# A two-layer graph network on one core: preparation and output in four parts, placing products behind the next window's ranks, layer 1 without loops

### What is the reference?

```python
h = relu(layernorm(x))
# layer 0: a message for each edge, mean at its destination, a norm
m = relu(concat(h[src], edge_attr) @ W1 + b1) @ W2 + b2
s = segment_sum(m, dst) / max(deg, 1) + h
x = x + gamma * normalised(s) + beta
h = relu(layernorm(x))
# layer 1: attention without a maximum, four heads of 16
q, k, v = h[src] @ Wq, h[dst] @ Wk, h[dst] @ Wv
e = exp(clip(sum_over_head(q * k), -10, 10))
x = x + segment_sum(e / (segment_sum(e, src)[src] + 1e-8) * v, src)
```

### Which lines change?

Four parts of tiles (12, 12, 12 and 13) replace the whole in `prepare` and `finish`: loads of x, the norm, the square root and the store of the result are done part by part, the count of sampled destinations comes ahead of the norm, and the node ids of the first two gather blocks are loaded in `prepare`. In `layer0` the 35 `places` products of a window are no longer spread over its nine groups of sums but stand between the second and the third chunk of ranks of the next window; their one-hots get two buffers; the last window's stand behind its own ranks. The loops of the windows end two windows earlier. In `layer1` the loops of four engines become straight code. `OH`, `OHv` and `RK` are indexed by the window's parity wherever they are used.

```diff
+PARTS = [(0, 12), (12, 24), (24, 36), (36, NT)]
...
-PAIR = 12 * PER
+PAIR = 2 * PER
...
         @block.sync
+            for c, (a, e) in enumerate(PARTS):
+                whole = min(e, NT - 1)
+                sp.dma_start(t["x"][:, a:whole, :], x[a * P:whole * P, :].rearrange("(t p) f -> p t f", p=P)).then_inc(s_x[c], 16)
+                if c == 0:
+                    sp.dma_start(si[:, :], sampled).then_inc(s_s, 16)
             sp.wait_ge(s_xz, 1)
-            sp.dma_start(t["x"][:, 0:NT - 1, :], x[0:(NT - 1) * P, :].rearrange("(t p) f -> p t f", p=P)).then_inc(s_x, 16)
-            sp.dma_start(t["x"][0:LAST, NT - 1, :], x[(NT - 1) * P:N_NODES, :]).then_inc(s_x, 16)
-            sp.dma_start(si[:, :], sampled).then_inc(s_s, 16)
+            sp.dma_start(t["x"][0:LAST, NT - 1, :], x[(NT - 1) * P:N_NODES, :]).then_inc(s_x[-1], 16)
+            for m in range(2):
+                sp.dma_start(t["block_ids"][m][:, :], src[P * WT * m:P * WT * (m + 1)].rearrange("(p k) -> p k", k=WT)).then_inc(t["ids_in"][m], 16)
...
-            act.wait_ge(s_h, 4)
-            act.activation(st[:, 2, :], st[:, 1, :], ACT.Sqrt, bias=t["eps"][:, 0:1], scale=1.0 / F).then_inc(s_sqrt, 1)
+
+            def root(c):
+                a, e = PARTS[c]
+                act.wait_ge(s_h, 5 * c + 4)
+                act.activation(st[:, 2, a:e], st[:, 1, a:e], ACT.Sqrt, bias=t["eps"][:, 0:1], scale=1.0 / F).then_inc(s_sqrt, 1)
+
+            root(0)
             act.wait_ge(s_c, 1)
             for g in range(NA + 1):
+                if g in (1, 4, 7):
+                    root(g // 3 + 1)
...
-            v.wait_ge(s_x, 32)
-            layer_norm(v, link, t["x"], t["h"], sq, st, s_h, s_sqrt, 1)
-            v.tensor_scalar(t["h"][:, 0:NT, :], t["h"][:, 0:NT, :], 0.0, None, ALU.max).then_inc(s_h, 1)
-
             v.wait_ge(s_s, 16)
             link(v.tensor_copy(sf[:, :], si[:, :]))
             link(v.tensor_tensor(under[:, :, :], sf[:, :].rearrange("p (a n) -> p a n", a=1).to_broadcast([P, NT, HEADS_PER]),
                                  t["first"][:, :].rearrange("p (t a) -> p t a", a=1).to_broadcast([P, NT, HEADS_PER]), ALU.is_lt))
             v.tensor_reduce(below[:, :], under[:, :, :], AX.X, ALU.add).then_inc(s_b, 1)
+            for c, (a, e) in enumerate(PARTS):
+                v.wait_ge(s_x[c], 32 if e == NT else 16)
+                layer_norm(v, link, t["x"], t["h"], sq, st, s_h, s_sqrt, c + 1, a, e)
+                v.tensor_scalar(t["h"][:, a:e, :], t["h"][:, a:e, :], 0.0, None, ALU.max).then_inc(s_h, 1)
...
             pe.wait_ge(s_c, 1)
-            pe.wait_ge(s_h, 5)
+            pe.wait_ge(s_b, 1)
+            pe.matmul(pc[:, :], t["ones"][:, 0:1], below[:, :], start=True, stop=True).then_inc(s_pc, 1)
             pe.wait_ge(s_w, 16 * 13)
             for g in range(NA + 1):
+                if g in (0, 3, 6, 9):
+                    pe.wait_ge(s_h, 5 * (g // 3 + 1))
-            pe.wait_ge(s_b, 1)
-            pe.matmul(pc[:, :], t["ones"][:, 0:1], below[:, :], start=True, stop=True).then_inc(s_pc, 1)
...
+
+
+def layer_norm(v, link, x, y, sq, st, s_h, s_sqrt, roots, a=0, e=NT):
+
+    full = [P, e - a, F]
+    b = lambda c: c.rearrange("p (t a) -> p t a", a=1).to_broadcast(full)
+    link(v.tensor_reduce(st[:, 0, a:e], x[:, a:e, :], AX.X, ALU.add))
+    link(v.tensor_scalar(st[:, 0, a:e], st[:, 0, a:e], 1.0 / F, None, ALU.mult))
+    link(v.tensor_tensor(y[:, a:e, :], x[:, a:e, :], b(st[:, 0, a:e]), ALU.subtract))
+    link(v.tensor_tensor(sq[:, a:e, :], y[:, a:e, :], y[:, a:e, :], ALU.mult))
+    v.tensor_reduce(st[:, 1, a:e], sq[:, a:e, :], AX.X, ALU.add).then_inc(s_h, 4)
     v.wait_ge(s_sqrt, roots)
-    link(v.reciprocal(st[:, 0, :], st[:, 2, :]))
-    link(v.tensor_tensor(y[:, 0:NT, :], y[:, 0:NT, :], b(st[:, 0, :]), ALU.mult))
+    link(v.reciprocal(st[:, 0, a:e], st[:, 2, a:e]))
+    link(v.tensor_tensor(y[:, a:e, :], y[:, a:e, :], b(st[:, 0, a:e]), ALU.mult))
...
-        block_ids = [sb(f"block_ids{n}", [P, WT], I32) for n in range(2)]
+        block_ids, s_bi = t["block_ids"], t["ids_in"]
-        OH = sb("bin_onehots", [P, WT, NT], BF16)
-        OHv = sb("bin_places", [P, WT, 2, NT], BF16)
+        OH = [sb(f"bin_onehots{n}", [P, WT, NT], BF16) for n in range(2)]
+        OHv = [sb(f"bin_places{n}", [P, WT, 2, NT], BF16) for n in range(2)]
-        RK = sb("rank_onehots", [P, WT, P], BF16)
+        RK = [sb(f"rank_onehots{n}", [P, WT, P], BF16) for n in range(2)]
...
-            for m in range(2):
-                block_ids_in(m)
...
             def window(n, s):
                 counts(n)
+                if not (isinstance(n, int) and n == 0):
+                    placed(n - 1)
+                if isinstance(n, int) and n == NT - 1:
+                    placed(n)
                 for g in range(NGR):
                     relu(n, s, g)
-                placed(n)
 
             for n in range(3):
                 window(n, n % 2)
-            with act.Fori(0, (NT - 3) // 2) as o:
+            with act.Fori(0, (NT - 5) // 2) as o:
                 window(o * 2 + 3, 1)
                 window(o * 2 + 4, 0)
+            for n in range(NT - 2, NT):
+                window(n, n % 2)
...
@@ -466,31 +485,30 @@
                 pe.wait_ge(s_cp, n + 1)
                 apart(pe, t)
                 for c in range(NC):
                     a, m = at_chunk[c], RC[c]
+                    if c == 2 and not first:
+                        placing(n - 1, 1 - s)
                     if not (first and c < 2):
                         pe.wait_ge(s_sel, n * NC + (c - 1))
-                    pe.matmul(prk[c % 2][:, 0:m * NT], upperb[:, :], OH[:, a:a + m, :], start=True, stop=False, skip_group_check=True)
-                    pe.matmul(prk[c % 2][:, 0:m * NT], nearer[:, :], OH[:, a:a + m, :], start=False, stop=False, skip_group_check=True)
+                    pe.matmul(prk[c % 2][:, 0:m * NT], upperb[:, :], OH[s][:, a:a + m, :], start=True, stop=False, skip_group_check=True)
+                    pe.matmul(prk[c % 2][:, 0:m * NT], nearer[:, :], OH[s][:, a:a + m, :], start=False, stop=False, skip_group_check=True)
                     for k in range(m):
                         last = pe.matmul(prk[c % 2][:, k * NT:k * NT + NT], t["idb"][0:WT, a + k:a + k + 1].to_broadcast([WT, P]), cnt[:, :],
                                          start=False, stop=(k == m - 1), skip_group_check=True)
                     last.then_inc(s_rk, 1)
 
-            def placing(n, g):
-                if g == 0:
-                    pe.wait_ge(s_rdy, n + 1)
-                    if not (isinstance(n, int) and n == 0):
-                        pe.wait_ge(s_row, n)
-                for k in range(g * QT, g * QT + tiles(g)):
-                    last = pe.matmul(ppl[:, :], OHv[:, k, :, :].rearrange("p c n -> p (c n)"), RK[:, k, :], start=(k == 0), stop=(k == WT - 1),
-                                     skip_group_check=True)
-                if g == NGR - 1:
-                    last.then_inc(s_pl, 1)
+            def placing(n, s):
+                pe.wait_ge(s_rdy, n + 1)
+                if not (isinstance(n, int) and n == 0):
+                    pe.wait_ge(s_row, n)
+                for k in range(WT):
+                    last = pe.matmul(ppl[:, :], OHv[s][:, k, :, :].rearrange("p c n -> p (c n)"), RK[s][:, k, :], start=(k == 0), stop=(k == WT - 1))
+                last.then_inc(s_pl, 1)
 
...
             def window(n, s, half):
                 bring(n, s)
+                if isinstance(n, int) and n == NT - 1:
+                    placing(n, s)
                 for g in range(NGR):
                     sums(n, s, half, g)
                     if g:
-                        placing(n, g - 1)
                         add(n, g - 1)
-                placing(n, NGR - 1)
                 add(n, NGR - 1)
 
             pe.wait_ge(s_c, 1)
             for n in range(3):
                 window(n, n % 2, n // 2)
-            with pe.Fori(0, (NT - 3) // 2) as o:
+            with pe.Fori(0, (NT - 5) // 2) as o:
                 window(o * 2 + 3, 1, o + 1)
                 window(o * 2 + 4, 0, o + 2)
+            for n in range(NT - 2, NT):
+                window(n, n % 2, n // 2)
...
-            def onehots(n):
-                if not (isinstance(n, int) and n == 0):
-                    v.wait_ge(s_pl, n)
+            def onehots(n, s):
+                if not (isinstance(n, int) and n < 2):
+                    v.wait_ge(s_pl, n - 1)
                 for a, m in PIECES:
-                    last = v.tensor_tensor(OH[:, a:a + m, :], wide(bins[:, a:a + m], m, NT), tall(t["rowb"][:, 0:NT], m, NT), ALU.is_equal)
+                    last = v.tensor_tensor(OH[s][:, a:a + m, :], wide(bins[:, a:a + m], m, NT), tall(t["rowb"][:, 0:NT], m, NT), ALU.is_equal)
                 last.then_inc(s_oh, 1)
...
                 decode(n, s, half)
-                onehots(n)
-                choose(n)
+                onehots(n, s)
+                choose(n, s)
```

(53 more changed lines are left out.)

### What does the profiler show before the change?

One profiled execution on the slowest core, in us unless ns is written; L12 is line 12 of the kernel. 1 busy time (PEld: TensorE's weight loads), 2 busy tenths in 40 slices (PEclk: granted clock), 3 DMA queues, 4 the chain that ended last, 5 costly groups with the idle time before them and its releaser, 6 DMA issues. The chain is left out here.

```text
span 3622.0 us, 80596 instructions
## 1 busy us (share of the span) xinstructions
PE 2361.1 (65%) x28686; PEld 1969.6 (54%) x28686; DVE 2691.1 (74%) x7882; ACT 818.5 (23%) x2133; POOL 2326.7 (64%) x2318
## 2 busy tenths in 40 slices
PE   4246665555556666555566666568888888888885
PEld 3134444434344444434444545368878887888884
DVE  5347776666667777666777774788988988889996
ACT  1001111101011111110111111234444444444442
POOL 1777777777777777777777750046656665666664
PEclk9867666666667676666666775589999999999998
DMA  3356555555556555555655550034434444444432
GB/s 71 91 142 153 131 129 128 129 128 129 129 136 151 137 129 129 129 128 128 154 141 129 131 133 1 0 116 142 141 130 143 141 142 131 141 141 143 142 135 86
DMA packets 174896, 451.90 MB, mean 125 GB/s; under 512 B 78204, under 2 KB 86172, under 8 KB 156460
## 3 DMA queue, kind: packets, MB, share of 16 engines
q1 hardware_dynamic: 116552, 393.72, 37.5%
q0 software_dynamic: 51712, 53.25, 7.4%
q10 hardware_dynamic: 6372, 1.41, 0.2%
HBM read 383.50 MB, written 64.73 MB: 124 GB/s over the span
## 5 line engine op out<-in xcount | busy, mean ns | idle before, releaser
L406 POOL DMA_INDIRECT gathered<-a_table,block_ids x1612 | 1586.0, 984 | 560.0 <-issue 491.3
L1064 POOL TENSOR_TENSOR messages<-messages 128x476 f32<-128x476 f32 x343 | 336.7, 982 | 564.8 <-DVE messages L1109 564.8
L597 DVE TENSOR_TENSOR messages<-messages 128x256 f32<-128x256 f32 (+1 forms) x441 | 184.3, 418 | 499.6 <-ACT messages L446 487.1
L445 ACT ACTIVATE messages<-before_relu 128x256 f32<-128x256 f32 (+1 forms) x441 | 167.6, 380 | 1529.0 <-PE before_relu L505 1526.9
L505 PE MATMUL before_relu<-rows_of_a,identity_f 128*128 128x256 f32 (+1 forms) x882 | 322.9, 454 | 258.8 <-DMA rows_of_a<-a_rows_by_edge 258.8
L988 PE MATMUL kv_up<-qkv_parts,gathers 128*128 128x128 bf16 x7203 | 461.5, 220 | 0.0
L1067 POOL TENSOR_TENSOR messages<-messages 128x476 f32<-128x476 f32 x343 | 398.9, 1163 | 62.1 <-POOL messages L1064 62.1
L988 PEld LDWEIGHTS kv_up<-qkv_parts,gathers 128*128 128x128 bf16 x7203 | 410.7, 98 | 0.0
L1025 ACT COPY scatter<-scatter_turned 128x896 bf16<-128x896 bf16 x343 | 310.9, 907 | 365.0 <-PE scatter_turned L975 365.0
L1084 DVE TENSOR_SCALAR gathers<-id_rows_spread,iota_part_from 128x1792 bf16<-128x1792 bf16 x343 | 384.8, 1122 | 4.6 <-DMA id_rows_spread<-id_rows 4.6
L997 PE MATMUL sums<-messages,scatter 128*128 128x204 bf16 x2401 | 278.1, 254 | 166.3 <-POOL messages L1067 166.3
(11 more groups left out here) (176 smaller groups left out, 3610.2 us busy)
## 6 DMA issues: line engine op xcount, KB each, us to landing
id_rows_spread<-id_rows SPq DMA_DIRECT2D x343, 448.0 KB, 3.6
edges_turned<-edge SPq DMA_DIRECT2D x196, 560.0 KB
rows_of_a<-a_rows_by_edge SPq DMA_DIRECT2D x49, 1120.0 KB
a_rows_by_edge<-gathered SPq DMA_DIRECT2D x44, 1120.0 KB, 4.3
gathered<-a_table,block_ids POOLq DMA_INDIRECT x1612
qkv_table<-qkv_parts SPq DMA_DIRECT2D x50, 144.0 KB, 3.5
a_rows_by_edge<-gathered SPq DMA_DIRECT2D x4, 576.0 KB, 2.8
a_table<-a_rows SPq DMA_DIRECT2D x13, 128.0 KB, 2.0
```

Of the source, the lines that this page charges most:

```text
L406: pool.indirect_dma_start(GB[s][:, k * F:k * F + F], None, atable, bass.IndirectOffsetOnAxis(block_ids[s][:, k:k + 1], 0)).then_inc(s_gb[s ...
L1064: pool.tensor_tensor(m[:, :, 1, :], m[:, :, 0, :], top[:, :, 0, :], ALU.subtract).then_inc(s_r1, 1)
```

### How fast was the old version?

| what | value |
|---|---|
| median of three runs | 3619.94 us |
| the profiled execution: its own time, its span | 3623.79 us, 3622.0 us |
| busy share: TensorE, its weight loads, VectorE, ScalarE, GpSimd | 65%, 54%, 74%, 23%, 64% |
| mean granted TensorE clock | 0.786 of full speed |
| gathers of layer 0 on GpSimd (line 406), 1612 | 1586.0 us busy, 491.3 us idle before them (issue) |
| first and last gather start | 71.0 us, 2147.2 us |
| products of the edge features' rows (line 505), idle until rows arrive | 258.8 us, 23 times |
| `places` products (line 490) in layer 0 | 1715, 35 in each window |

### Faster or slower?

The edit cost 3.1% of the run time.

The kernel became slower: 3734.38 us, median of three runs (3730.8 to 3734.54), against 3619.94 us before; the ratio is 1.031 with a 95% interval of 1.0287 to 1.0334. The profiled execution has a span of 3729.0 us against 3622.0 us, 107 us more.

The account below looks back on a forecast made before the run. Layer 0 was taken to hang first on GpSimd's gathers, then on the windows, layer 1 on its four engines together. Preparation 17, windows 7, layer 1 17 and output 4 sum to 45 us: 3575 us, range 3557 to 3590.

Parts of the forecast that it names:

- The preparation's term: Preparation: norm in parts and sampled count first let TensorE start its table near 17.5 us, not 33.0; 17 us gained.
- the gathers begin near 54 us, 17 us, all kept, as their pace doesn't change: Layer 0's GpSimd gathers: begin near 54 instead of 70.95 us, the whole 17 us kept since their pace doesn't change.
- windows run back to back are 3 to 4 us shorter, three of them, less 4 us for the last: 7 us: Layer 0's last windows: places products move into TensorE's 5.43 us gap; some 11 us saved, about 4 lost, net 7 us.
- two turns of layer 1's loop cost 8 us each, with the entry 17 us: Layer 1: sums lie 11.4 us apart at a turn against 3.43 us steadily; straight code saves 17 us.
- the output in parts gives 4 us: Output: a 10 us store starts at 3612; in parts only the last quarter is left, saving 4 us.
- The strongest way to the other side: Straight code of twice the length stalls on instruction loads, 0.3 us in 252 units, 76 us: 3651 us; chance of slower 0.03.

### Why was the prediction wrong?

**The main cause.** The prediction was 3575 us, with a range of 3557 to 3590; 3734 us were measured against 3620 us before. VectorE's loop over the windows of layer 0 begins 26 instructions later in the program, 24 of them from the norm in four parts. It then touches four pieces of instructions of 8192 bytes instead of three, and its code is brought anew at every turn, in five packets. VectorE stands 9.4 us after each branch and about 4 us more where the first piece ends (the first edge), 295 us in 22 turns. The proof: with 24 one-element memsets of VectorE put ahead of its windows, and nothing else changed, the changed kernel took 3582 us (the kernel before took 3627 us beside it); with 8 of them 3750 us. The kernel before, with 12 such memsets and no part of the change, took 3750 us instead of 3627 us; with 4 it took 3626 us beside 3618 us, which is no difference that single runs can tell.

**The step that failed.** The preparation's term was priced by its start alone: the gathers begin 17 us earlier, "all kept". The prediction had no term for what the preparation's added instructions do to the loops behind them. With the changed preparation alone the kernel took 3811 us beside 3618 us: 193 us lost in place of 17 us gained.

**Why 295 us of waiting cost 146 us.** Two windows take 77 to 80 us of work, and the gathers deliver rows for two in 90 us. Before, turns lasted 79 to 93 us, the long ones waiting for rows. With 13 us of waiting in each, all turns lasted 89 to 92 us: the waiting filled time that windows had spent on rows (TensorE waited 258.8 us for rows before and 66.1 us after) and lengthened the other turns in full. Layer 0 ended at 2335 us; with the 24 memsets ahead it ended at 2187 us.

**Step "the gathers begin near 54 us, 17 us, all kept, as their pace doesn't change": the start was right, "all kept" failed.** The first gather began at 53.86 us instead of 70.95 us. But the step assumed that after an earlier start layer 0 goes on as before. The last gather began at 2212.1 us instead of 2147.2 us: the SyncE queue issues the windows' loads and the blocks' stores in one order, so late windows hold up the stores and the gathers' buffers with them. Around 1100 us two stores lie 66.7 us apart instead of 45, the second right behind a load of edges that had waited for a window's sums. With the whole change and the 24 memsets that place the loop's code better, the stores lay 45 us apart again, and the last gather began at 2133.5 us, 13.8 us earlier than before: then most of the 17 us was kept.

**Step "windows run back to back are 3 to 4 us shorter, three of them, less 4 us for the last: 7 us": its parts were smaller, its sum stays open.** The 35 `places` products of a window do fit in TensorE's gap ahead of the third chunk of ranks (3.97 us, with 1.83 us of idle time left). But a turn of two free windows went from 80 to 77.6 us, so a window gained 1.2 us. The nine groups of sums followed each other at 1.60 us before and at 1.54 us after, although 0.39 us of products had left each of them: the products had filled time in which a group's messages are still on their way through ScalarE and VectorE (this reading of the timeline is argued, not tried). The last window got longer, 42.1 us from row to row instead of 39.2 us. With the 24 memsets ahead, layer 0 ended 18.8 us earlier than before: 13.8 us with the last gather and 5.0 us behind it. With the moved products alone the kernel took 3620.4 us instead of 3626.6 us (ratio 0.9982, 0.9972 to 0.9991), 6.2 us less, but in its trace layer 0 ended 1.3 us later than in the trace of the kernel before. So what this step is worth, between nothing and some 6 us, isn't settled.

**Step "two turns of layer 1's loop cost 8 us each, with the entry 17 us": right.** From its first to its last row layer 1 took 17.6 us less, 1160.3 us instead of 1177.9 us.

**Step "the output in parts gives 4 us": nearly right.** From the last row of layer 1 to the end it took 3.0 us less.

**The sum of these steps came out without the failure, in part by luck.** With the 24 memsets ahead of the loop the change gave 3582 us against 3627 us, 44 us less (41 us between the two traces), where 45 had been added up. In the traces layer 0 gave 18.8 us instead of 24, and the stage between the layers, which no step had named, gave 1.6 us.

**The strongest way to the other side was named in the wrong place.** The prediction feared slow instruction loads in the straight code of layer 1. There they cost nothing that shows: the units keep their 3.43 us. It is the jump back that costs. The trace of before had such rows at a turn of layer 1's loop:

```profile
2701.09 0.50 PE L975 MATMUL scatter_turned<-identity_bf,gathers 128*128 128x128 bf16 x3 [3.73 <-issue]
2701.16 0.62 DVE L1098 TENSOR_TENSOR products<-queries,kv_up 128x448 f32<-128x448 f32 x1 [3.72 <-issue]
2704.15 0.61 PE L975 MATMUL scatter_turned<-identity_bf,gathers 128*128 128x128 bf16 x4 [2.57 <-issue]
```

TensorE was idle for 3.73 us and then 2.57 us with nothing to wait for, and VectorE for 3.72 us, while at the turns of layer 0's loop VectorE lost 0.24 us. The prediction counted this turn as a gain (11.4 us between two sums instead of 3.43 us) and never asked why the other loop was free of such waits, nor whether the change left it so.

**How much code stays on the chip.** The Trainium skill's page "Advanced Engine Details and Errata", section "Sequencer and Instruction Queues", under "ISA Cache", gives 32 KB (128 KB on TensorE) in lines of 16 KB, "Only 2 cache lines!", and calls this configurable per engine. The runs agree with 32 KB for VectorE: a loop that touches three pieces of 8 KB stays, and one that touches four doesn't, which fits room for four if the piece behind the loop is brought as well (5 packets a turn where the loop touches four). They differ on the line. The times alone don't tell 8 KB from 16 KB, since both put an edge 15 and 271 instructions into the changed kernel's loop. But the packets of queue 14 have 8192 bytes, and one starts at each turn at instruction 142 to 146, 128 behind the first edge; those of queue 8 have 16384 bytes (2.72 MB in 166). The measurement decides, for this program.

What stays open: that queue 14 brings VectorE's code is inferred, from counts that rise by 5 packets a turn exactly when VectorE waits, and from packets that start when VectorE stands at the end of a piece. Why the wait after the branch is 9.4 us here and 4.0 and 4.3 us at the two turns of the old loop of layer 1 wasn't tried; in layer 0 the other transfers are larger (edges and rows of a window), which may or may not be the reason. In layer 0 the packet itself starts only some 7 us after the branch; what fills these 7 us isn't known.

### What carries over to other kernels?

When a change adds or removes instructions ahead of a loop that just fits, read the "issue" wait of the loop's first operation in each engine, once a turn, before and after: in this kernel 0.2 us meant that the code stayed, several us that it was brought anew. Count that engine's instructions in the loop and where it begins; if a loop is near the limit, shorten it or shift its start, which a few empty operations ahead of it can do. A gain in one stage should be timed in that stage's own rows, since here gains of some 41 us together were real and were hidden by a loss in a loop that hadn't been thought of.

### What did the runs show of the hardware?

- A taken branch of VectorE cost 0.24 us while its loop's code stayed and 9.4 us when it did not; four instructions more ahead of the loop cost nothing that could be told, twelve cost 124 us of 3627.
- VectorE's code came in pieces of 8192 bytes, 128 instructions: the packets of a turn started with VectorE at instructions 0, 15, 20, 142 to 146 and 271 to 277 of its loop.
- The wait at the first edge behind the branch depended on how soon it was reached: 5.0 us (110.6 us in 22) 7 instructions behind the branch, 4.1 us (90.2 us in 22) at 15, about 0.8 us at 29. At the later edges of the same loop, 143 and 271 instructions in, there was no such wait.
- Adding work made a kernel 4% faster: 24 memsets, 3582 us instead of 3734 us (the kernel before took 3627 us beside the first and 3620 us beside the second).
